# Pairwise products of 27 features: four slots of x, four tiles' flat part copied from memory to memory

**Trace summary.** The page is one execution under the profiler, slowest core; times in us unless marked ns, Lnnn a source line. Parts: engine busy times, 40 slices in busy tenths (PEclk is TensorE's granted clock), DMA queues, the critical chain, the costliest instruction groups (busy, mean ns, idle before and its releaser), DMA issues.

```text
span 152.2 us, 5811 instructions
## 1 busy us (share of the span) xinstructions
PE 126.0 (83%) x2584; PEld 116.3 (76%) x2584; DVE 73.6 (48%) x178; ACT 70.3 (46%) x153; POOL 3.7 (2%) x10
## 2 busy tenths in 40 slices
PE   0569684977499899999998999999998999998620
PEld 0558674966499789999897899999988999988620
DVE  4042724337026367365564664746655656374320
ACT  3053351543163733745666437375565264744410
POOL 1000000000000002000000010000000100000010
PEclk9999999999659999999999999999999999999995
DMA  4999999999999999999999999999999999999313
GB/s 156 443 429 436 422 418 433 429 414 306 425 426 421 415 432 420 420 421 437 421 421 425 425 418 420 427 432 432 429 418 429 418 416 403 419 418 425 151 73 145
DMA packets 5529, 59.62 MB, mean 392 GB/s; under 512 B 592, under 2 KB 592, under 8 KB 1552
## 3 DMA queue, kind: packets, MB, share of 16 engines
q1 hardware_dynamic: 4752, 56.63, 89.3%
q0 software_dynamic: 768, 2.88, 4.9%
HBM read 28.31 MB, written 31.19 MB: 391 GB/s over the span
## 4 chain that ended last, share of the span: by engine, by line
PE 76%; issue 7%; DMA 6%; ACT 4%; DVE 2%; SPq 1%; POOLq 0%; DVEq 0%
PE gram_ps L179 37%; PE tr_ps L157 31%; PE tr_ps L192 7%; DMA tile_x<-in_x_dram 6%; DVE pairs L261 2%; ACT gram L244 2%; ACT gram L239 1%; ACT xT L230 1%; SPq L117 1%; POOLq L45 0%; DVEq L45 0%; DVEq L254 0%; POOLq L89 0%
## 5 line engine op out<-in xcount | busy, mean ns | idle before, releaser
L157 PE MATMUL tr_ps<-ident,tile_x 128*128 128x128 f32 x432 | 57.2, 286 | 10.3 <-DMA tile_x<-in_x_dram 6.9
L179 PE MATMUL gram_ps<-xT 128*53 128x52 f32 x2048 | 58.8, 216 | 6.3 <-issue 6.3
L179 PEld LDWEIGHTS gram_ps<-xT 128*53 128x53 f32 x2048 | 54.4, 131 | 11.8 <-issue 11.5
L157 PEld LDWEIGHTS tr_ps<-ident,tile_x 128*128 128x128 f32 x432 | 49.4, 146 | 12.8 <-issue 11.2
L230 ACT COPY xT<-tr_ps 128x512 f32<-128x512 f32 x64 | 39.4, 639 | 40.0 <-PE tr_ps L157 39.3
L230 DVE COPY xT<-tr_ps 128x384 f32<-128x384 f32 x64 | 34.5, 557 | 40.6 <-PE tr_ps L157 38.3
L239 DVE COPY gram<-gram_ps 117x416 f32<-117x416 f32 x16 | 9.5, 592 | 22.2 <-PE gram_ps L179 22.2
L239 ACT COPY gram<-gram_ps 117x416 f32<-117x416 f32 x16 | 8.1, 505 | 25.5 <-PE gram_ps L179 25.5
L244 DVE COPY gram<-gram_ps 26x416 f32<-26x416 f32 x32 | 18.7, 584 | 0.8
L192 PE MATMUL tr_ps<-ident,gram 117*128 117x117 f32 x104 | 14.0, 285 | 3.0 <-ACT gram L244 1.7
L244 ACT COPY gram<-gram_ps 26x416 f32<-26x416 f32 x32 | 15.9, 496 | 0.7
(11 more groups left out here) (1 smaller groups left out, 0.1 us busy)
## 6 DMA issues: line engine op xcount, KB each, us to landing
out_dram<-tile_x SPq DMA_DIRECT2D x16, 1728.0 KB, 35.8
tile_x<-in_x_dram SPq DMA_DIRECT2D x15, 1728.0 KB, 18.4
out_dram<-pairs POOLq DMA_DIRECT2D x4, 702.0 KB, 12.2
tile_x<-in_x_dram SPq DMA_DIRECT2D x1, 896.0 KB, 4.6
tile_x<-in_x_dram SPq DMA_DIRECT2D x1, 832.0 KB, 6.2
```

The costliest lines, as they stand in the source:

```text
L157: last = nc.tensor.transpose(tr_ps[fill % 2][:, half, f - f0, :], tile_x[slot][:, f, :], ident[:])
L179: last = nc.tensor.matmul(gram_ps[g][HALF_ROW * h:HALF_ROW * h + half_rows, q, 0:half_cols], two.rearrange("p b f -> p (b f)")[:, 1:HALF * ...
```

**Old kernel.**

| | before |
|---|---|
| time, median of 3 runs | 154.04 us (153.82 to 154.08) |
| profiled execution, its own time | 154.02 us |
| its span | 152.2 us |
| TensorE matmul busy | 126.0 us (83%) |
| VectorE, ScalarE busy | 73.6, 70.3 us |
| moved by DMA | 59.62 MB, mean 392 GB/s |
| mean granted TensorE clock | 0.965 of full speed |

**Computes.**

```python
# r_embeddings: (2048, 27, 128) f32
interactions = jnp.einsum('bfd,bgd->bfg', embeddings, embeddings)
flat_interactions = interactions[:, _TRIU_I, _TRIU_J]      # np.triu_indices(27, k=1): 351 pairs
flat_embeddings = embeddings.reshape(B, -1)                # 3456 columns
return jnp.concatenate([flat_embeddings, flat_interactions], axis=1)
```

**Modification.**

`tile_x` has four slots in place of eight, so each tile of a group has one slot and TensorE's loop holds the transposes once. The loop makes one pass more: its first pass only transposes tile 0, which lands in four parts (tile 1 in two), by the code at the loop's end. The flat parts of tiles 0 to 3 are no longer stored from SBUF; `copy_flat` moves them from the input to the output in memory, tile 0 between the loads of tiles 5 and 6, tiles 1 to 3 behind the last stores. From tile 8 on loads and stores alternate. The pairs of the first three groups are stored in two parts, with small transfers (`steer`) ahead of each that shift which DMA engines serve the rest; the last group's pairs are stored by SyncE behind the copies. The copies of the last gram unit are split over both engines.

```diff
 HALF_ROW = 64
 SUPER = 4
 BANK = 512
-X_SLOTS = 8
+FROM_MEMORY = 4
+FIRST_ENGINE = 5
 def build(nc, x, out):
...
     gram_units = 2
     gram_unit = groups // gram_units
     assert gram_unit * HALF_ROW == 2 * BANK
-    slots = X_SLOTS
-    rounds = tiles // slots
-    assert slots == 2 * SUPER and tiles == rounds * slots
+    slots = SUPER
+    assert FROM_MEMORY == slots and tiles == supers * slots
     fills = units * (SUPER + 1)
     tr_cut = [(feats * u + units - 1) // units for u in range(units + 1)]
-    half_cut = [0, tr_cut[units // 2], feats]
     turn_cut = [(firsts * u + units - 1) // units for u in range(units + 1)]
     pair_at = [f * firsts - f * (f - 1) // 2 for f in range(feats)]
...
         tile_x = [sb(f"tile_x{s}", [P, feats, dim]) for s in range(slots)]
         xT = [sb(f"xT{s}", [P, P, feats]) for s in range(2)]
         gram = sb("gram", [used, SUPER * groups, firsts])
+        steer_to = sb("steer_to", [16, 2 * supers, 2, 8])
         pairs = [sb(f"pairs{s}", [P, GROUP, n_pairs]) for s in range(2)]
         tr_ps = [ctx.enter_context(nc.psum_tensor(f"tr_ps{s}", [P, 2, BANK // P, P], F32)) for s in range(2)]
...
         ident_zero = sem("ident_zero")
         consts_ready = sem("consts_ready")
-        first_half = [sem(f"first_half{h}") for h in range(2)]
+        tile0_part = [sem(f"tile0_part{u}") for u in range(1, units)]
+        tile1_half = sem("tile1_half")
         x_loaded = [sem(f"x_loaded{s}") for s in range(slots)]
+        flat_copied = sem("flat_copied")
         x_stored = [sem(f"x_stored{s}") for s in range(slots)]
         tr_filled = sem("tr_filled")
         tr_copied = [sem(f"tr_copied{s}") for s in range(2)]
         gram_filled = sem("gram_filled")
         gram_copied = [sem(f"gram_copied{s}") for s in range(2)]
+        last_copied = sem("last_copied")
         block_copied = [sem(f"block_copied{n}") for n in range(2)]
         pairs_stored = [sem(f"pairs_stored{s}") for s in range(2)]
+        steered = sem("steered")
+        last_pairs_stored = sem("last_pairs_stored")
...
         def filled(fill):
             return fill + 1 if fill < units + 2 else fill + 1 - units
+        def copied(fill):
+            return fills + 2 * (fill // 2 + 1)
         def wait_fill_copied(eng, fill):
-            eng.wait_ge(tr_copied[fill % 2], 2 * (fill // 2 + 1))
+            eng.wait_ge(tr_copied[fill % 2], copied(fill))
         def halves(u):
             f0, f1 = tr_cut[u], tr_cut[u + 1]
...
         def rows(ap, t):
             return ap[bass.ds(t * P, P)]
+        def pairs_out(s):
+            dst = out[bass.ds(s * P * SUPER, P * SUPER)].rearrange("(t b) n -> t b n", b=GROUP)
+            return dst[:, :, flat:flat + n_pairs]
         block = ctx.enter_context(nc.Block())
         @block.sync
         def _(sp):
             def load(t):
+                if t >= slots:
+                    sp.wait_ge(tr_filled, filled(tr_fill(t - slots, units - 1)))
+                if t >= slots + FROM_MEMORY:
+                    sp.wait_ge(x_stored[t % slots], 16 * ((t - FROM_MEMORY) // slots))
                 sp.dma_start(tile_x[t % slots][:], rows(x, t)).then_inc(x_loaded[t % slots], 16)
             def store(t):
-                if t == 0:
-                    for h in range(2):
-                        sp.wait_ge(first_half[h], 16)
-                else:
-                    sp.wait_ge(x_loaded[t % slots], 16 * (t // slots) + (0 if t % slots == 0 else 16))
+                sp.wait_ge(x_loaded[t % slots], 16 * (t // slots + 1))
                 dst = rows(out, t)[:, 0:flat].rearrange("p (f d) -> p f d", f=feats)
                 sp.dma_start(dst, tile_x[t % slots][:]).then_inc(x_stored[t % slots], 16)
-            for h in range(2):
-                f0, f1 = half_cut[h], half_cut[h + 1]
-                sp.dma_start(tile_x[0][:, f0:f1, :], x[0:P, f0:f1, :]).then_inc(first_half[h], 16)
-            for t in range(1, slots):
+            def copy_flat(t):
+                sp.dma_start(rows(out, t)[:, 0:flat], rows(x, t).rearrange("p f d -> p (f d)")).then_inc(flat_copied, 16)
+            for u, landed in enumerate([x_loaded[0]] + tile0_part):
+                f0, f1 = tr_cut[u], tr_cut[u + 1]
+                sp.dma_start(tile_x[0][:, f0:f1, :], x[0:P, f0:f1, :]).then_inc(landed, 16)
+            for h, landed in enumerate((x_loaded[1], tile1_half)):
+                f0, f1 = tr_cut[2 * h], tr_cut[2 * h + 2]
+                sp.dma_start(tile_x[1][:, f0:f1, :], x[P:2 * P, f0:f1, :]).then_inc(landed, 16)
+            for t in (2, 3, 4, 5):
                 load(t)
-            for t0 in range(0, tiles - slots, SUPER):
-                for t in range(t0, t0 + SUPER):
-                    store(t)
-                for t in range(t0, t0 + SUPER):
-                    sp.wait_ge(tr_filled, filled(tr_fill(t, units - 1)))
-                    sp.wait_ge(x_stored[t % slots], 16 * (t // slots + 1))
-                    load(t + slots)
-            for t in range(tiles - slots, tiles):
-                store(t)
-            for s in range(min(2, supers)):
-                sp.wait_ge(pairs_stored[s], 16 * ((supers - s + 1) // 2))
+            copy_flat(0)
+            load(6)
+            load(7)
+            store(4)
+            store(5)
+            for t in range(slots + FROM_MEMORY, tiles):
+                load(t)
+                store(t - 2)
+            store(tiles - 2)
+            store(tiles - 1)
+            for t in range(1, FROM_MEMORY):
+                copy_flat(t)
+            for u in (units - 2, units - 1):
+                wait_fill_copied(sp, turn_fill(supers - 1, u))
+            sp.dma_start(pairs_out(supers - 1), pairs[(supers - 1) % 2][:]).then_inc(last_pairs_stored, 16)
+            sp.wait_ge(flat_copied, 16 * FROM_MEMORY)
             for s in range(slots):
-                sp.wait_ge(x_stored[s], 16 * ((tiles - s + slots - 1) // slots))
+                sp.wait_ge(x_stored[s], 16 * (tiles - FROM_MEMORY) // slots)
+            for s in range(2):
+                sp.wait_ge(pairs_stored[s], 32 * (supers // 2 - s))
+            sp.wait_ge(steered, 16 * 2 * (supers - 1))
+            sp.wait_ge(last_pairs_stored, 16)
         @block.gpsimd
         def _(pool):
...
             pool.wait_ge(ident_zero, 1)
             nc.gpsimd.affine_select(out=ident[:], in_=ident[:], compare_op=ALU.not_equal, fill=1.0, base=0,
                                     pattern=[[-1, P]], channel_multiplier=1).then_inc(consts_ready, 1)
-            for s in range(supers):
+            def steer(n, count):
+                pool.dma_start(steer_to[0:count, n, :, 0:4], x[0:count, 0:2, 0:4]).then_inc(steered, 16)
+            def store_pairs(s, p0, p1):
+                pool.dma_start(pairs_out(s)[p0:p1], pairs[s % 2][p0:p1]).then_inc(pairs_stored[s % 2], 16)
+            most = P - P // 16
+            for s in range(supers - 1):
+                steer(2 * s, FIRST_ENGINE)
                 for u in (units - 2, units - 1):
                     wait_fill_copied(pool, turn_fill(s, u))
-                dst = out[bass.ds(s * P * SUPER, P * SUPER)].rearrange("(t b) n -> t b n", b=GROUP)
-                pool.dma_start(dst[:, :, flat:flat + n_pairs], pairs[s % 2][:]).then_inc(pairs_stored[s % 2], 16)
+                store_pairs(s, 0, most)
+                steer(2 * s + 1, 9 - FIRST_ENGINE)
+                store_pairs(s, most, P)
         @block.tensor
         def _(pe):
-            def wait_slot_free(fill, i=0):
-                pe.wait_ge(tr_copied[fill % 2], fills * i + 2 * (fill // 2))
-            def transpose_unit(slot, u, fill, i=0):
-                if fill >= 2:
-                    wait_slot_free(fill, i)
+            def wait_slot_free(fill, w):
+                pe.wait_ge(tr_copied[fill % 2], fills * w + copied(fill) - fills - 2)
+            def transpose_unit(slot, u, fill, w):
+                wait_slot_free(fill, w)
                 for half, (f0, f1) in enumerate(halves(u)):
                     for f in range(f0, f1):
                         last = nc.tensor.transpose(tr_ps[fill % 2][:, half, f - f0, :], tile_x[slot][:, f, :], ident[:])
                 last.then_inc(tr_filled, 1)
-            def transpose_next(slot, m, g, r, i):
-                if g == 0:
-                    pe.wait_ge(x_loaded[slot], 16 if slot == 0 else 16 * r + 16)
+            def transpose_next(m, g, w):
+                slot = (m + 1) % SUPER
                 for u in (2 * g, 2 * g + 1):
-                    transpose_unit(slot, u, units + pass_fill(m, u), i)
-            def gram_products(m, g, i):
+                    if u == 0:
+                        pe.wait_ge(x_loaded[slot], 16 * w + (16 if slot == 0 else 0))
+                    elif slot == 0:
+                        pe.wait_ge(tile0_part[u - 1], 16)
+                    elif slot == 1 and u == 2:
+                        pe.wait_ge(tile1_half, 16)
+                    transpose_unit(slot, u, units + pass_fill(m, u), w)
```

(71 more changed lines are left out.)

**Estimate beforehand.** It took the DMA engines, then a short serial tail, to bound the kernel before: start 1.7, transfers 143.4, last landing about 2, outside the span 1.8, bubbles about 0.3, summing to 149.2 us, range 146.3 to 152.8.

**Effect.** The edit cost 3.3% of the run time.

The changed kernel took 159.18 us (158.22 to 160.02, 6 runs) against 154.03 us (153.82 to 154.43, 6 runs): a ratio of 1.033, 95% interval 1.029 to 1.037. The profiled execution took 158.48 us, with a span of 156.7 us against 152.2.

A forecast was written before the change was run, and what follows sets the result against it.

The forecast's parts named there:

- the DMA engines set the end: Whole span: the two data queues take 143.4 of 152.2 us before; after the change, the last pairs wait for the queue.
- the transfers stay at 143.4 us: Both data queues: the change moves the same bytes, four flat parts from memory to memory replacing four stores, so 143.4 us stays.
- a slow copy as the strongest way to the other side: Flat copies: if one takes half as long again as 4.2 us, four add 8.5 us, giving 157.7; slower overall had chance 0.15.
- four slots leave bubbles of at most about 1 us: Load queue: at least one 4.2 us transfer is always in flight, so bubbles reach at most about 1 us, at tile 7.
- the idle tail gets filled: From 142 us on, about 7 us idle before: three copies of 4.2 us each keep the queue full behind TensorE.
- a wait of 5.5 us for tile 8: TensorE at tile 8: loads ahead of stores remove this wait, so TensorE should end near 135 us.

**Why the prediction was wrong.**

The forecast added up 1.7 us of start, 143.4 us of DMA transfers, about 2 us for the last pairs to land, 0.3 us of idle time between transfers and 1.8 us outside the span: 149.2 us. The kernel took 159.18 us. Its profiled execution (158.48 us) has 151.4 us of transfers, 5.3 us in the rest of the span and 1.8 us outside it, so 8.0 of the 9.3 us between that execution and the forecast lie in one term, the transfers.

That the DMA engines set the end was right. In the changed kernel the last pairs are ready at 142.9 us, and SyncE waits 12.4 us more for their store to land behind the rest of the queue.

That the transfers stay at 143.4 us, because the same bytes move and a copy from memory to memory takes the 4.2 us of any other tile, was wrong, and this is the step that failed. The main cause of the slower time is that the same 59.5 MB held the DMA engines for 151.4 us, 8.0 us longer, while only 3.5 us were gained outside the transfers. The runs show three parts of it:

- The copies in memory, 2.2 to 2.6 us of transfers, are what a run shows to cost the most time. With their source alone changed to SBUF the transfers took 148.8 us and the kernel 155.77 us, 3.4 us less of the 5.1 that the change had added; and with these four copies alone put into the kernel before, that kernel went from 153.87 to 156.46 us. While the copies ran the engines were as busy as ever (a share of 1.01) and moved 348 GB/s, where the same stretch with an SBUF source moved 424. A tile of 1728 KB then takes 5.1 us and not 4.2.
- The steered and split pairs stores, 2.0 to 2.4 us of transfers, for which the forecast had no term. With the pairs stored whole the transfers took 149.0 us, but the time stayed at 159.18 us, since 8.3 us of the span then lay outside them. With the copies from SBUF as well, steering was worth 2.2 us (155.77 for 157.94).
- The rest, 3.4 us, which comes with four slots and the order of loads and stores: with the copies from SBUF and the pairs stored whole, transfers still took 146.8 us.

The forecast had named a slow copy as the strongest way to the other side, with 157.7 us, and gave it too little weight: no row of the kernel before priced such a transfer, and the sum used the price of another kind. That the measured time is near 157.7 us is chance: a copy took about 0.9 us longer and not 2.1, and the other losses made up the difference.

Why a copy in memory is slower was not tested apart. One reading fits: every byte of it passes HBM twice, so 348 GB/s through the engines is 696 GB/s at the memory. The Trainium skill (HBM Reference, Specifications (TRN2)) gives about 716 GB/s for the memory that two cores share; half of that, 358 as an estimate from the page's figure, is near the 348 measured, so the trace agrees there. But from 146 to 150 us the changed kernel moved only 289 GB/s, which that bound doesn't explain. There a quarter of the tile packets took over 0.9 us, as one in six did from 34 to 44 us, so the loss of the early stretches may be in it too.

That four slots leave bubbles of at most about 1 us held as far as idle engines go: by the shares of 0.99 from 24 to 60 us about 0.4 us were idle. What failed is that each transfer in flight was taken to have its usual length. With the copies from SBUF the kernel was still 1.9 us slower than before (155.77 for 153.87); the rate from 24 to 44 us was 349 GB/s (398 before) and from 44 to 60 us 377 (423 before), 4.0 us' worth of transfers, of which the shares of 0.96 and 0.98 leave about 1.1 us to idle engines. Part of the loss is the order: loads and stores issued in turn, alone and with eight slots, lost 2.0 us' worth of transfers from 44 to 60 us and 1.2 us of time. Idle engines would have been more without the early copy: with it moved to the end the DMA share fell to 0.85 and the kernel took 157.67 us. What makes transfers longer in this first third, at a share near 1, stays open; the kernel before shows a short piece of it too (306 GB/s in one of its 40 slices, near 36 us), and no run shows one as deep between 68 and 88 us.

That the idle tail gets filled was right, though by less than forecast. Outside the transfers the span held 8.8 us before (152.2 - 143.4) and 5.3 us after (156.7 - 151.4), where 3.7 were forecast. The new order didn't do that by itself: with the pairs stored whole it was 8.3 us. Steering shortened it, at the price above.

That TensorE would lose a wait of 5.5 us for tile 8 and end near 135 us was a misread row: the 5.5 us were the wait for the first tile. It ended at 142.5 us. Its transposes began at 7.6 us, and from 60 to 120 us it was busy for 58.5 of 60 us, as before, so it couldn't catch up. The last pairs had to wait for the queue even so; whether an earlier TensorE would have freed the slots for loads 6 and 7 sooner, and so shortened the run, no run shows.

**What to carry to other kernels.**

A transfer from memory to memory can't be priced by the bytes of a load or a store; where a kernel is bound by DMA, time one such copy first, for four of them cost 2.6 us alone and 3.4 us in the changed kernel. Read GB/s beside the DMA share: a share of 1 says that the engines are taken, not that they move what they could. An idle tail is only worth filling if what fills it (fewer slots, loads just in time, steered stores) doesn't slow the transfers ahead of it. And look up in the timeline where a long wait stands before counting on its end: the row of 5.5 us was the start of the kernel.

**What the runs showed of the hardware.**

With both ends in memory the 16 engines moved 347 to 348 GB/s from 134 to 146 us, and 424 to 425 from SBUF to memory, at the same place in the queue. Nearly every packet was longer (median 0.64 us for 0.52 from 142 to 146 us).

The engines don't end together. In the kernel before, its DMA row in 40 slices of the window from 142 to 153 us:

```profile
DMA  2514120111010101011015999999500000000000
GB/s 101 251 50 201 50 101 0 50 30 50 0 50 0 50 0 50 0 50 50 0 50 214 403 337 403 337 368 368 199 15 15 31 15 10 0 0 0 0 0 0
```

Until the last pairs start near 148 us, a tenth of the engines' time is still busy with stores. The trace has 15 tile packets in flight at 141 us, five at 143, and from 144.5 to 149.3 us one at a time, each begun as the last ends, as a single engine with work left over would move them. So a mean share near 0.1 in this tail is not sixteen engines that are nearly free.
